# Reordering the prologue of a six-layer attention and FFN kernel: mask as bf16 bits, first weights in halves, one root for both sequences, ScalarE's table loaded first

## The chip, the cores and the metric

The kernel runs on the 8 cores of one Trainium2 chip, each with 2 of the 16 sequences and with no exchange between cores. The metric is the device time in microseconds of the slowest core. Before the change it is 491.56 us, the median of 3 runs (491.29 to 491.68).

## The reference

For each of 16 sequences x (256 x 128, float32):

```python
x = x + first_attention(layernorm(x))       # one head, q and k of 16 columns, causal mask, values = its input
y = layernorm(x)
for i in range(6):                          # DEPTH
    y = attn_layer(shift(y), Wqkv[i], ...) + y   # 16 heads of 64, l2-normed and rotated q, k; windows of 32
    y = ffn_layer(shift(y), ...) + y             # layernorm, 128 -> 2*341, gelu gate, 341 -> 128
x = x + y
```

`shift` moves the second half of the columns down by one token. A query of the window attention sees its own window of 32 and the one before, under a mask of 0 and -1e30.

## The kernel before, in words

Each core holds two sequences (B = 2) as four tiles of 128 tokens (NT = 4; TPB = 2 tiles of one sequence). Every engine has its own program, with an order written out by hand, and waits on counting semaphores.

The **prologue** (some 30 us) computes the first attention and both layernorms around it. SyncE's queue issues all loads in one run (L241 to L264): x, the identity, the first attention's weights, the causal mask `cmask`, `rot` and `qks` (rotary tables and scales), the window mask (L261, as float32, into the buffer of the squares), `vecs`, `centre`, and the output and FFN weights of layer 0. ScalarE's queue issues the 1536 KB of `wqkv` of layer 0 in one piece once x is there (L879).

- VectorE takes the statistics of x (`means`, L574), then for sequence 0 and again for sequence 1 an inverse root in ten small steps (`deviations`, L598) and the scaled rows (`normed`, L611, L614). It casts the identity (L625) and the window mask (L627) to bf16, and then, for r = 0 and 1, scales and masks the scores of the first attention and takes their maximum (L632, L634, L636). Later it adds the first attention to x (`add_first_attention`, L638, L647) and takes statistics, root and rows again.
- TensorE transposes the rows of sequence 0 and 1 (L305), projects q and k (L311), forms the scores (L316), transposes the probabilities (L323) and applies them (L329), each for both sequences in turn; `first_rows` (L333, L337) transposes the second layernorm. Before the first projection of layer 0 (L364) it waits for both casts and for `vecs` and `centre` (L342, L343).
- ScalarE copies the transposed rows (L884), adds the biases (L888), then copies four of six column groups of `wqkv` into `w_hi` (`split_weights`, L898), and only then takes the exponentials of both sequences (L906), each with the copy of the transposed probabilities behind it (L909). The other two groups follow `first_rows(0)`.
- GpSimd zeroes buffers (L1061 to L1067), multiplies `rot` and `qks` into the tables of layer 0 (`tables(0)`, L1086), waits for both maxima, and forms `w_lo` = raw - w_hi, two column groups at a time (L1076), the second two after the second layernorm of sequence 0 and the last two after that of sequence 1.

The **main part** walks 24 units (6 layers x 4 tiles), each in two halves of 8 heads, in a software pipeline over all engines. The change does not touch it; it starts when the first rows, `w_hi`, `w_lo` and the tables are there. A column group c is used by head half c // 3.

## Time and profile before

| what | value |
|---|---|
| median of 3 runs | 491.56 us |
| the profiled execution: time / span of its slowest core | 492.75 / 491.0 us |
| spans of the eight cores | 488.2 to 491.0 us |
| busy share of TensorE, VectorE, ScalarE, GpSimd | 91, 89, 81, 67% |
| first landing of x, on core 6 | 4.03 us |

The profiled execution is 1.75 us longer than the span of its slowest core: that much lies before the first and behind the last instruction. It is 1.19 us above the median of the runs. In the rows, a count like x4 merges neighbouring instructions of one kind, and the second number is the time from the first one's start to the last one's end. `f32` matmuls show as two instructions each. What stands in brackets is how long the engine was idle and what released it.

### The profile page before, as it was taken

How to read it: one execution, taken by the hardware profiler on the slowest of the kernel's cores; microseconds unless marked ns; L12 is line 12 of the kernel's file. 1: busy time of each engine (PE TensorE's matmuls, PEld its weight loads, DVE VectorE, ACT ScalarE, POOL GpSimd, SP SyncE). 2: the span in 40 equal slices, each digit the busy share in tenths (PEclk: the TensorE clock that was granted, in tenths of full speed). 3: DMA queues.
4: the chain of work that ended last, by engine and by line, in shares of the span. 5: the costliest groups of instructions: out<-in, count | busy, mean ns of one | idle time of the engine just before them, and what ended most of it. 6: DMA issues, size and time to landing. Idle time of an engine off the chain costs nothing.

```text
span 491.0 us, 14427 instructions; the slowest of 8 cores (488.2 to 491.0 us)
## 1 busy us (share of the span) xinstructions
PE 446.0 (91%) x5072; PEld 360.7 (73%) x5072; DVE 435.1 (89%) x1248; ACT 399.2 (81%) x774; POOL 327.8 (67%) x298
## 2 busy tenths in 40 slices
PE   2748798999999999999999999999999999999975
PEld 0426576887787787788888788788788778878873
DVE  4388999999999999999999999999999999999744
ACT  1534678988999989999989899989999989889851
POOL 4446778768678687687786886876867866666400
PEclk9977899999999999999999999999999999999988
DMA  7504011062001161101161100351100410110100
GB/s 189 177 1 161 12 46 34 19 200 86 24 23 34 31 229 45 46 2 33 46 214 45 45 15 20 88 189 30 44 18 18 131 33 3 44 33 4 50 5 13
DMA packets 19747, 30.47 MB, mean 62 GB/s; under 512 B 2142, under 2 KB 12380, under 8 KB 18908
## 3 DMA queue, kind: packets, MB, share of 16 engines
q1 hardware_dynamic: 19532, 27.97, 18.6%
q10 hardware_dynamic: 144, 1.57, 1.0%
q8 instruction: 42, 0.69, 0.6%
q14 instruction: 29, 0.24, 0.2%
HBM read 18.26 MB, written 0.26 MB: 38 GB/s over the span
## 4 chain that ended last, share of the span: by engine, by line
PE 30%; DVE 29%; POOL 16%; issue 13%; ACT 7%; DMA 4%; SPq 1%; DVEq 0%; ACTq 0%; POOLq 0%
POOL rotated L1114 10%; POOL rotated L1102 6%; PE bank L435 5%; PE bank L405 5%; DVE turned L696 4%; PE bank L364 4%; DVE ssq L701 4%; PE bank L386 3%; DVE rotated L684 3%; PE bank L365 3%; PE bank L371 3%; DVE total L754 3%; DMA squares<-in_wmask 3%; ACT squares L934 2%; PE bank L417 2%
## 5 line engine op out<-in xcount | busy, mean ns | idle before, releaser
L1114 POOL TENSOR_TENSOR rotated<-rotated,root_y 128x512 f32<-128x512 f32 x96 | 99.4, 1046 | 104.8 <-DVE root_y L596 101.3
L1102 POOL TENSOR_TENSOR rotated<-rotated,turned 128x512 f32<-128x512 f32 x96 | 123.2, 1284 | 0.5
L934 ACT ACTIVATE squares<-bank 128x512 f32<-128x512 f32 x96 | 56.7, 594 | 26.3 <-PE bank L371 26.3
L364 PE MATMUL bank<-w_lo,xs_hi 128*128 128x512 f32 x144 | 67.1, 466 | 5.9 <-DVE rotated L684 4.3
L386 PE MATMUL bank<-ident,rotated 128*128 128x128 f32 x384 | 59.8, 282 | 7.7 <-POOL rotated L1114 7.5
L684 DVE TENSOR_TENSOR rotated<-bank,tab 128x512 f32<-128x512 f32 x96 | 65.6, 683 | 1.2 <-ACT squares L934 0.5
L876 ACT ACTIVATE pt<-bank 64x512 f32<-64x512 f32 x96 | 56.9, 592 | 10.9 <-PE bank L417 8.5
L696 DVE TENSOR_TENSOR turned<-bank,tab 128x512 f32<-128x512 f32 x96 | 63.3, 681 | 0.5 <-ACT squares L934 0.4
L701 DVE TENSOR_REDUCE ssq<-squares 128x8 f32<-128x512 f32 x96 | 62.9, 677 | 0.0
L435 PEld LDWEIGHTS bank<-pt,vring 128*64 128x64 f32 x1536 | 50.9, 137 | 14.2 <-issue 11.8
L386 PEld LDWEIGHTS bank<-ident,rotated 128*128 128x128 f32 x384 | 43.5, 142 | 23.5 <-POOL rotated L1114 20.5
L876 ACT ACTIVATE qbd<-bank 64x512 f32<-64x512 f32 x96 | 56.7, 590 | 4.0 <-PE bank L386 1.1
L435 PE MATMUL bank<-pt,vring 128*64 128x64 f32 x1536 | 57.6, 226 | 2.0 <-ACT pt L876 2.0
L1106 POOL TENSOR_TENSOR probs<-probs,total 128x512 f32<-128x512 f32 x48 | 50.3, 1047 | 13.5 <-DVE total L757 13.5
L405 PEld LDWEIGHTS bank<-k_t,qbd 128*64 128x64 f32 x1536 | 48.7, 138 | 14.1 <-issue 14.1
L371 PE MATMUL bank<-w_hi,xs_lo 128*128 128x512 f32 x144 | 58.7, 435 | 0.0
L365 PE MATMUL bank<-w_hi,xs_hi 128*128 128x512 f32 x144 | 58.7, 407 | 0.0
L405 PE MATMUL bank<-k_t,qbd 128*64 128x64 f32 (+1 forms) x1536 | 55.3, 225 | 0.0
L1076 POOL TENSOR_TENSOR w_lo<-raw,w_hi 128x512 fp32r<-128x512 f32 x36 | 45.2, 1277 | 13.9 <-DVE vring L614 7.1
L481 PE MATMUL bank<-f_n,w 128*128 128x128 f32 (+1 forms) x288 | 50.3, 302 | 4.6 <-DVE f_n L774 1.0
L447 PE MATMUL bank<-ot,wo 128*128 128x128 f32 x384 | 51.5, 278 | 0.0
L447 PEld LDWEIGHTS bank<-ot,wo 128*128 128x128 f32 x384 | 49.2, 194 | 1.9
(111 smaller groups left out, 863.5 us busy)
## 6 DMA issues: line engine op xcount, KB each, us to landing
vring<-vring SPq DMA_DIRECT2D x48, 192.0 KB, 2.4
raw<-in_wqkv SPq DMA_DIRECT2D x5, 1536.0 KB, 7.9
wo<-in_wo SPq DMA_DIRECT2D x6, 512.0 KB, 5.6
w<-in_w SPq DMA_DIRECT2D x6, 341.0 KB
raw<-in_wqkv ACTq DMA_DIRECT2D x1, 1536.0 KB, 12.6
vring<-vring SPq DMA_DIRECT2D x24, 64.0 KB, 2.2
qks<-in_qks SPq DMA_DIRECT2D x6, 128.0 KB, 3.1
w<-in_w SPq DMA_DIRECT2D x6, 128.0 KB
```

The lines of the kernel that those rows point to most:

```text
L364: mm(dst[:], xh, w_lo[:, buf, cols], start=True, stop=False)
L365: mm(dst[:], xh, w_hi[:, buf, cols], start=False, stop=False)
L386: ins = transpose(bank[:, 128 * hp:128 * hp + 128], rotated[:, n % 2, s, 128 * hp:128 * hp + 128], ident[:])
L405: ins = mm(p_s[64 * p:64 * p + 64, at + skip:at + 2 * WIN], qbd[:, n % 2, hp, w, :, :].rearrange("p e t -> p (e t)"), k_t[:, slot, hp, WIN ...
L435: ins = mm(o[:, :, j, :], vring[:, n % RING_V, j, 128 * hp + DH * k:128 * hp + DH * k + DH], pt[:, n % 2, 2 * quad + j, p, :, WIN * k:WIN ...
L447: ins = mm(p_f[:, 0:TILE], wo[:, layer % 2, PAIRS * hh + k, :], ot[:, (CPU * u + hh) % RING_V, k, :], start=(hh == 0 and k == 0), stop=(hh ...
L684: v.tensor_tensor(rotated[:, n % 2, s, :].rearrange("p (h d) -> p h d", h=HPC), src, cos, ALU.mult).then_inc((W.rot_q, W.rot_k)[s], 1)
L696: v.tensor_tensor(turned[:, n % 2, s, :].rearrange("p (h x f) -> p h x f", h=HPC, x=2), swapped, sin, ALU.mult).then_inc((W.rot_q, W.rot_k ...
L701: v.tensor_reduce(ssq[:, n % 2, HPC * s:HPC * s + HPC], squares[:, n % 2, s, :].rearrange("p (h d) -> p h d", h=HPC), AX.X, ALU.add).then_ ...
L876: return A(dst, src, ACT.Copy)
L1102: gp.tensor_tensor(x, x, turned[:, n % 2, s, :], ALU.add).then_inc((W.add_q, W.add_k)[s], 1)
L1114: gp.tensor_tensor(x, x, root_y[:, n % 2, HPC * s:HPC * s + HPC].unsqueeze(2).to_broadcast([128, HPC, DH]), ALU.mult).then_inc((W.norm_q, ...
```

## The change

The window mask is made on the host as the upper 16 bits of its float32 values and loaded straight into the bf16 buffer, so it is half as large, and its cast on VectorE goes. `wqkv` of layer 0 comes in two halves, column groups 0 to 2 and 3 to 5, each with a semaphore; `rot` and `qks` are issued after the first half has landed, and the window mask, `vecs`, `centre` and the FFN loads after the second. VectorE takes one root over all four tiles in the first layernorm; the cast of the identity goes behind the maxima. ScalarE begins with a one-column copy, which draws the load of its table ahead of all else; its copies into `w_hi` are spread between the exponentials and the copies of the first attention. GpSimd makes the tables of layer 0 after the first two groups of `w_lo`. TensorE's instructions stay as they were, but for the semaphores of one wait.

```diff
--- before.py
+++ after.py
@@ -67,7 +67,9 @@
     m[:, :, :, :, 0] = np.where(a > b, MASKED, 0.0)[:, None, None, None]
     m[:, 0, :, 0, 0] = MASKED
     m[:, :, :, :, 1] = np.where(a < b, MASKED, 0.0)[:, None, None, None]
-    c["wmask"] = m[:, :, :, ORDER].reshape(128, TPB, 512).astype(np.float32)
+    m = m[:, :, :, ORDER].reshape(128, TPB, 512).astype(np.float32)
+
+    c["wmask"] = np.ascontiguousarray((m.view(np.uint32) >> 16).astype(np.uint16)).view(np.float32)
     half = np.arange(0, DH, 2, dtype=np.float32)
     inv_freq = (1.0 / 10000.0 ** (half / DH)).astype(np.float32)
     t = np.arange(S, dtype=np.float32)
@@ -187,7 +189,6 @@
         mean_var = area[:, 1740:1740 + 2 * NT].rearrange("p (t k) -> p t k", t=NT)
         wqk_t = area[:, 1640:1672].rearrange("p (s e) -> p s e", s=2)
         bqk = area[0:E, 1680:1682]
-        wmask_f = squares[:, 0]
         rooms = (flat(rotated, "p a b c -> p (a b c)"), flat(ot, "p a b c -> p (a b c)"))
         sets = []
         for r, room in enumerate(rooms):
@@ -200,7 +201,7 @@
             one.b_x, one.b_qk, one.b_sc, one.b_pt = ps[4 * r:4 * r + 4]
             sets.append(one)
 
-        names = """x_load id_load cload causal_load mask_load mload wload wo_load ffn_load qks_load out_done
+        names = """x_load first_load_0 first_load_1 id_load cload causal_load mask_load mload wload wo_load ffn_load qks_load out_done
             stats a_mean m_step a_normed a_tr a_trc a_qk a_qkc a_sc a_masked a_max a_exp a_rec
             a_ptr a_ptc a_av a_x1 y_normed y_tr x_first consts pool_zero
             w_hi_ready w_lo_ready tab_ready xs_hi_ready xs_lo_ready
@@ -243,8 +244,6 @@
             sp.dma_start(wqk_t, a["wqk_t"]).then_inc(W.cload, 16)
             sp.dma_start(bqk, a["bqk"]).then_inc(W.cload, 16)
             sp.dma_start(cmask, a["cmask"]).then_inc(W.causal_load, 16)
-            sp.dma_start(rot[:], a["rot"]).then_inc(W.qks_load, 16)
-
             def load_qks(layer):
                 sp.dma_start(qks[:, layer % 2], a["qks"][:, layer]).then_inc(W.qks_load, 16)
 
@@ -257,8 +256,11 @@
                              ).then_inc(W.ffn_load, 16)
                 sp.dma_start(w2[0:FCH[whole], k, whole], a["w2"][layer, 128 * whole:FF]).then_inc(W.ffn_load, 16)
 
+            sp.wait_ge(W.first_load_0, 16)
+            sp.dma_start(rot[:], a["rot"]).then_inc(W.qks_load, 16)
             load_qks(0)
-            sp.dma_start(wmask_f, a["wmask"]).then_inc(W.mask_load, 16)
+            sp.wait_ge(W.first_load_1, 16)
+            sp.dma_start(wmask[:].bitcast(F32), a["wmask"]).then_inc(W.mask_load, 16)
             sp.dma_start(vecs[:], a["vecs"]).then_inc(W.mload, 16)
             sp.dma_start(centre[:], a["centre"]).then_inc(W.mload, 16)
             load_ffn(0)
@@ -339,7 +341,8 @@
 
             first_rows(0)
 
-            pe.wait_ge(W.consts, 2)
+            pe.wait_ge(W.consts, 1)
+            pe.wait_ge(W.mask_load, 16)
             pe.wait_ge(W.mload, 16 * 2)
 
             turns = dict.fromkeys(("q", "p", "k", "v", "o", "hidden", "hidden_1", "hidden_2", "out"), 0)
@@ -597,10 +600,10 @@
 
             def deviations(k, r):
 
-                tiles = slice(TPB * r, TPB * r + TPB)
+                tiles = slice(TPB * r, TPB * r + TPB) if k else slice(0, NT)
                 s, y, t = (st[:, i, tiles] for i in (1, 2, 3))
-                before = ROOT * (B * k + r)
-                dve.wait_ge(W.a_mean, NT * k + TPB * r + TPB)
+                before = ROOT * (k + r)
+                dve.wait_ge(W.a_mean, NT * k + tiles.stop)
                 v.tensor_scalar(s, mean_var[:, tiles, 1], ROOT_SCALE, ROOT_SCALE * LN_EPS, ALU.mult, ALU.add
                                 ).then_inc(W.m_step, 1)
                 for step in range(1, ROOT):
@@ -618,13 +621,9 @@
             dve.wait_ge(W.x_load, 16)
             for r in range(B):
                 means(0, r)
+            deviations(0, 0)
             for r in range(B):
-                deviations(0, r)
                 normed(r).then_inc(W.a_normed, 1)
-            dve.wait_ge(W.id_load, 16)
-            v.tensor_copy(ident_b[:], ident[:]).then_inc(W.consts, 1)
-            dve.wait_ge(W.mask_load, 16)
-            v.tensor_copy(wmask[:], wmask_f).then_inc(W.consts, 1)
             dve.wait_ge(W.causal_load, 16)
             for r, k_ in enumerate(sets):
                 dve.wait_ge(W.a_sc, r + 1)
@@ -634,6 +633,8 @@
                 v.tensor_tensor(k_.sc, k_.sc, cmask[:, 1, :, :], ALU.add).then_inc(W.a_masked, 1)
                 dve.wait_ge(W.a_masked, 2 * r + 2)
                 v.tensor_reduce(k_.mx, k_.sc, AX.X, ALU.max, negate=True).then_inc(W.a_max, 1)
+            dve.wait_ge(W.id_load, 16)
+            v.tensor_copy(ident_b[:], ident[:]).then_inc(W.consts, 1)
 
             def add_first_attention(r):
 
@@ -875,8 +876,13 @@
             def copy(dst, src):
                 return A(dst, src, ACT.Copy)
 
+            act.wait_ge(W.pool_zero, 1)
+            copy(f_sq[:, 0:1], hid[:, 0, 0:1])
             act.wait_ge(W.x_load, 16)
-            act.dma_start(raw[:], a["wqkv"][0]).then_inc(W.wload, 16)
+            halves_of = "p (w h c) -> p w h c"
+            for h in range(CPU):
+                act.dma_start(raw[:].rearrange(halves_of, w=3, h=CPU)[:, :, h, :],
+                              a["wqkv"][0].rearrange(halves_of, w=3, h=CPU)[:, :, h, :]).then_inc((W.first_load_0, W.first_load_1)[h], 16)
 
             act.wait_ge(W.cload, 16 * 2)
             for r, k_ in enumerate(sets):
@@ -890,24 +896,41 @@
 
             def split_weights(layer, c):
 
-                wait(act, W.wload, 16 * (layer + 1))
+                if layer == 0:
+                    act.wait_ge((W.first_load_0, W.first_load_1)[c // 3], 16)
+                else:
+                    act.wait_ge(W.wload, 16 * layer)
                 wait(act, W.q_done, NT * CPU * (layer - 1))
                 wait(act, W.k_done, NT * CPU * (layer - 1))
                 wait(act, W.v_done, NT * CPU * (layer - 1))
                 cols = chunk_cols(c)
                 copy(w_hi[:, layer % 2, cols], raw[:, cols]).then_inc(W.w_hi_ready, 1)
 
-            early = 4
-            for c in range(early):
-                split_weights(0, c)
-            for r, k_ in enumerate(sets):
+            def first_exponents(r):
+
+                k_ = sets[r]
                 act.wait_ge(W.a_max, r + 1)
                 for t in range(TPB):
                     A(k_.sc[:, t, :], k_.sc[:, t, :], ACT.Exp, bias=k_.mx[:, t:t + 1],
                       accum_out=k_.sum[:, t:t + 1]).then_inc(W.a_exp, 1)
+
+            def first_probs(r):
+
+                k_ = sets[r]
                 act.wait_ge(W.a_ptr, r + 1)
                 copy(k_.pt, k_.b_pt[:].rearrange("p (k q) -> p k q", k=TPB)).then_inc(W.a_ptc, 1)
-            act.wait_ge(W.pool_zero, 6)
+
+            split_weights(0, 0)
+            split_weights(0, 1)
+            first_exponents(0)
+            split_weights(0, 2)
+            first_probs(0)
+            first_exponents(1)
+            split_weights(0, 3)
+            first_probs(1)
+            split_weights(0, 4)
+            split_weights(0, 5)
+            act.wait_ge(W.pool_zero, 7)
 
             def split_rows(u):
 
@@ -925,8 +948,6 @@
                     split_rows(TPB * r + t)
 
             first_rows(0)
-            for c in range(early, CHUNKS):
-                split_weights(0, c)
 
             def square(n, s):
                 wait(act, W.k_done if s else W.q_done, n + 1)
@@ -1058,6 +1079,7 @@
         def _(pool):
             gp = nc.gpsimd
 
+            gp.memset(hid[:, 0, :], 0.0).then_inc(W.pool_zero, 1)
             gp.memset(X[:, :, 0:1], 0.0).then_inc(W.pool_zero, 1)
             gp.memset(Y[:, :, 0:1], 0.0).then_inc(W.pool_zero, 1)
             gp.memset(k_t[:], 0.0).then_inc(W.pool_zero, 1)
@@ -1085,10 +1107,10 @@
                     scales = qks[:, layer % 2, k].unsqueeze(1).to_broadcast([128, TPB, 2, DH])
                     gp.tensor_tensor(tab[:, layer % 2, k], rot[:, k], scales, ALU.mult).then_inc(W.tab_ready, 1)
 
-            tables(0)
             pool.wait_ge(W.a_max, B)
             for c in range(2):
                 split_weights(0, c)
+            tables(0)
             pool.wait_ge(W.y_normed, 1)
             for c in range(2, 4):
                 split_weights(0, c)
```

## Rows read from the trace of the kernel before

**Rows 1.** The cores: span and mean granted TensorE clock of the slowest
```profile
core 6: 491.0 us, clock 0.975
```

**Rows 2.** Chain that ended last, 0 to 60 us, in order of time: start us, us, what
```profile
4.13 12.68 DMA squares<-in_wmask
```

**Rows 3.** Timeline, VectorE, core 6: start us, us, line, op, count [idle before <-releaser]
```profile
4.03 0.49 DVE L577 BATCH_NORM_STATS2 vring<-x_tok 128x6 f32<-128x128 f32 x2 [4.03 <-DMA x_tok<-in_x]
...
6.99 0.60 DVE L614 TENSOR_SCALAR vring<-x_tok,vring 128x128 f32<-128x128 f32 x2
...
9.28 0.60 DVE L614 TENSOR_SCALAR vring<-x_tok,vring 128x128 f32<-128x128 f32 x2
...
16.84 0.69 DVE L627 CAST wmask<-squares 128x1024 bf16<-128x1024 f32 x1 [6.82 <-DMA squares<-in_wmask]
17.45 0.68 DVE L632 TENSOR_TENSOR rotated<-bank,vring 128x512 f32<-128x512 f32 x1
...
24.76 0.61 DVE L647 SCALAR_TENSOR_TENSOR x_tok<-bank,rotated,x_tok 128x128 f32<-128x128 f32 x2 [3.06 <-PE bank L329]
```

**Rows 4.** Timeline, TensorE, core 6
```profile
7.73 0.66 PE L305 MATMUL bank<-ident,vring 128*128 128x128 f32 x2 [7.73 <-DVE vring L614]
9.94 0.69 PE L305 MATMUL bank<-ident,vring 128*128 128x128 f32 x2 [1.54 <-DVE vring L614]
10.56 1.89 PE L311 MATMUL bank<-rotated,vring 128*16 128x256 f32 x4
12.24 1.91 PE L311 MATMUL bank<-ot,vring 128*16 128x256 f32 x4
14.08 2.07 PE L316 MATMUL bank<-rotated 16*128 16x256 f32 x4
...
20.76 1.12 PE L323 MATMUL bank<-ident,rotated 128*128 128x128 f32 x4 [2.90 <-ACT rotated L906]
22.56 2.07 PE L329 MATMUL bank<-vring,rotated 128*128 128x128 f32 x8 [0.69 <-ACT rotated L876]
...
26.18 1.16 PE L329 MATMUL bank<-vring,ot 128*128 128x128 f32 x8 [0.69 <-ACT ot L876]
...
30.50 0.77 PE L364 MATMUL bank<-w_lo,xs_hi 128*128 128x512 f32 x1 [1.48 <-ACT xs_hi L876]
```

**Rows 5.** Timeline, ScalarE, core 6
```profile
8.48 1.28 ACT L876 ACT_TABLE_LOAD   x1 [8.48 <-PE bank L305]
9.78 0.38 ACT L876 ACTIVATE rotated<-bank 128x256 f32<-128x256 f32 x1
...
12.48 0.82 ACT L888 ACTIVATE rotated<-bank,vring 16x256 f32<-16x256 f32 x2 [1.43 <-PE bank L311]
...
16.63 2.19 ACT L876 ACTIVATE w_hi<-raw 128x512 fp32r<-128x512 f32 x4 [1.62 <-DMA raw<-in_wqkv]
19.61 0.51 ACT L906 ACTIVATE rotated<-rotated 128x256 f32<-128x256 f32 x1 [0.80 <-DVE rotated L636]
```

**Rows 6.** Timeline, GpSimd, core 6
```profile
13.55 1.40 POOL L1086 TENSOR_TENSOR tab<-rot,qks 128x256 f32<-128x256 f32 x2
21.70 2.50 POOL L1076 TENSOR_TENSOR w_lo<-raw,w_hi 128x512 fp32r<-128x512 f32 x2 [6.75 <-DVE ot L636]
28.60 2.50 POOL L1076 TENSOR_TENSOR w_lo<-raw,w_hi 128x512 fp32r<-128x512 f32 x2 [4.40 <-DVE vring L614]
```

**Rows 7.** DMA issues, 0 to 30 us: queue, count, KB each, us from issue to landing
```profile
raw<-in_wqkv ACTq DMA_DIRECT2D x1, 1536.0 KB, 12.6
vring<-in_cmask SPq DMA_DIRECT2D x1, 512.0 KB, 5.4
...
centre<-in_centre SPq DMA_DIRECT2D x1, 64.0 KB, 12.1
```

**Rows 8.** Timeline, TensorE, core 0, where the engine ran faster
```profile
13.32 1.13 PE L316 MATMUL bank<-rotated 16*128 16x256 f32 x4
```

**Rows 9.** Groups by line, whole span: loads of ScalarE's tables | busy us, mean ns
```profile
L964 ACT ACT_TABLE_LOAD x22 | 28.2, 1283 | 0.4
```

## Prediction, made before the changed kernel was run

> **What bounds the kernel now.** I first read the list of cores, since the metric is the slowest one: core 6 sets the profiled execution [rows 1]. The change edits the prologue alone, so I read the chain that ended last over the first 60 us. The reader is to see that for most of the first 17 us it is no computation: it is one load, the window mask, on its way from 4.13 us for 12.68 us [rows 2]. Then I read the timelines of the engines, to see what waits for that load and what would be late next.
>
> On VectorE [rows 3] the engine has nothing to do for 6.82 us and then casts the mask (16.84). Right behind it in program order stands the scaling of the first scores (17.45), which needs nothing of the window mask. On TensorE [rows 4] the scores of sequence 0 start at 14.08 and take 2.07 us. The probabilities' product ends at 22.56 + 2.07 = 24.63, and VectorE goes on at 24.76 [rows 3]: 0.13 us from an end on TensorE to VectorE. So the first scores were usable at 14.08 + 2.07 + 0.13 = 16.28, and the mask held VectorE 17.45 - 16.28 = 1.17 us longer. TensorE's own run, 10.56 to 16.28, is next in line behind the mask; its start hangs on ScalarE's table load and on the second root.
>
> **The change part by part**, on core 6, in order of time.
>
> *One root.* The rows of sequence 1 are now written right behind those of sequence 0: from about 7.50 instead of 9.28 (rows of sequence 0 begin at 6.99 and take 0.60 for two) [rows 3]. The single root costs no more than one of the two before; ten steps on four columns I take to last what they last on two, as both are far below the 0.60 us of two 128-column operations. TensorE starts the first pair of transposes at 7.73 and can start the next group 0.62 us after a pair (9.94 to 10.56) [rows 4]: second pair at 8.35, free at 8.97.
>
> *Table at once.* The load sits at 8.48 for 1.28 us, and the first copy starts at 9.78 [rows 5]. Moved into the first 4 us, where ScalarE has only to wait for x, it costs nothing; its cover is x, which lands at 4.03 [rows 3], and if that were gone, at most 1.28 us would come back. The copy then runs from 8.48 to 8.86, and the projections of q and k can start at 8.97 instead of 10.56. Either edit alone gives little: without the root the second transposes still stand at 9.94 in front; without the table the copy ends at 10.16, and the projections start at about 10.23, 0.33 us early. Together: 1.59 us.
>
> *TensorE to the first scores.* Two groups of projections at 12.24 - 10.56 = 1.68 us each, then 0.16 us (13.92 to 14.08) [rows 4]: scores of sequence 0 at 8.97 + 3.36 + 0.16 = 12.49. ScalarE's bias step comes 1.92 us after the first projection and takes 0.82 [rows 4, 5], so it ends at 11.71, in time. The scores reach VectorE at 12.49 + 2.07 + 0.13 = **14.69**.
>
> *No cast of the mask.* VectorE is free from 8.1 us on and starts at 14.69 instead of 17.45: **2.76 us**, made of 1.17 for the mask and 1.59 for root and table. `cmask` was issued first and took 5.4 us [rows 7]; it is there by about 8.
>
> *ScalarE's copies of the weights.* Two now stand between the biases and the exponentials: from 13.42 (the second bias step moves with TensorE), four took 2.19 us [rows 5], so two end at 14.5, if the first half of the weights is there. The exponentials are due at 19.61 - 2.76 = 16.85. The third copy (0.6 us) lies in the wait for the transposes of the probabilities, the fourth in the same wait of sequence 1. None delays anything; the cover of the two copies is the 2.1 us of VectorE's masking, and if it were gone they would cost 1.1 us.
>
> *The loads.* The half's landing has no row. `cmask` (512 KB) took 5.4 us, the whole of `wqkv` (1536 KB) 12.6 [rows 7]; by size, 768 KB are between, 7.2 us, so about 11.2 us, and less where rot, qks and masks no longer run beside it. That is the value I take. It costs something only if it lands after 16.85 - 1.1 = 15.7; the upper bound is the landing of the whole, which released ScalarE at 16.63 [rows 5]: a cost of 0.9 us. Lower bound: no cost, and no gain either. Rot and qks then land at the latest some 12.7 us [rows 2] after 11.2, at 24; the mask and centre are needed by the first projection, at 30.50 - 2.76 = 27.74 [rows 4].
>
> *GpSimd.* `tables(0)` took 1.40 us; `w_lo` ran 2.50 us from 21.70, and the next two groups began only at 28.60 [rows 6]. So 4.4 us lie free behind the first pair, and the tables go there. At 24 us for rot the tables would end by 25.4, before 28.60 - 2.76 = 25.84. The small memset put first takes far less than the 4 us before x. *VectorE's cast of the identity* goes into its idle 3 us ahead of 24.76 [rows 3]. All cost nothing.
>
> *Sum.* Everything from 17.45 on hangs on the chain through VectorE, ScalarE and TensorE, and moves as one, because the main part has no clock time of its own: 492.75 - 2.76 = 489.99 us for this execution. The runs stand 1.19 us lower, at 491.56: **488.8 us**. A measurement of this kernel can tell about 0.2%, 1.0 us, from no change.
>
> **The rivals.**
>
> *A. TensorE's clock is higher on every core.* In core 6 the scores took 2.07 us, in core 0 the same line took 1.13 [rows 8], about half, as at the upper of TensorE's two clock levels (2.4 and 1.2 GHz); the projections had kept the engine at work just before. With less idle time ahead of the scores and 1.1 us less behind them, more cores may rise in time. Where the slowest core does, 0.94 us more is gained: 487.9. Where the clock also holds over the shorter gap, the transposes and the product of sequence 0 go faster too: the product took 2.07 us for sequence 0 and 1.16 for sequence 1 [rows 4], another 0.9: 487.0. Against it: the time is that of the slowest core, and one of eight that stays low is enough. The Trainium skill (TensorE: Matmul & The Clock Gate, Part 1) says that the point of the rise varies from run to run of the same kernel; the traces of cores 0 and 6 agree.
>
> *B. Late first half.* It lands like the whole, at 16.6: 0.9 us lost, 489.7. For it: the same queue carries both halves. Against: far fewer bytes travel beside it.
>
> *C. The table is the wrong one.* The first load of before served copy, bias and exponential. If the early copy drew a set without the exponential, a second load of 1.28 us would stand before the first exponential, in part behind VectorE's masking: up to 488.8 + 1.3 = 490.1. Against: 22 loads belong to the exponentials of the main part [rows 9], each after a gelu, and none to those of the prologue; the first instruction is of the same kind as before. The Trainium skill (ScalarE: Activation LUTs, Table sets) says that cheap functions are in every set, so a copy alone does not name one; by its 2.66 us for a switch the result would be 491.5.
>
> *D. Slower: the loads behind the second half.* TensorE waits for the mask, `vecs` and `centre` in front of its first projection, due at 27.74. `centre` is issued some 1.3 us after the second half has landed, and took 12.1 us before [rows 7]. So the second half is free of cost until 27.74 - 12.1 - 1.3 = 14.3 us; after that each us is one lost. At 17.1 the whole gain is gone; if the halves, in three pieces of 2 KB per partition instead of one of 12 KB, landed only at 18.6, the cost would be 4.3 us: 493.1. For it: the whole landed at 16.6. Against: 12.1 us was its price with the whole of `wqkv` moving beside it; behind both halves few loads remain.
>
> **How the numbers follow.** Forecast 58%. A 24%, B 8%, C 3%, D 4%, and 3% for a gain that shrinks below 1 us in some other way (a landing of x or a clock that differs late in the run). Range: 486.9 (A in full) to 490.2 (B, plus half a microsecond for the spread of the runs). Faster by over 0.2%: forecast, A, B and most of C, 93%; within 0.2%: 4%; slower: 3%.
>
> **What would show it.** Right: no cast of the mask, first scaling on VectorE at 14.7 us (13.8 where TensorE's clock has risen), projections of q and k at 9.0, table load before 4 us, exponentials within 0.1 us of the first maximum, the addition of the first attention at 22.0, first projection of layer 0 at 27.7. Wrong: ScalarE waiting for the half in front of a weight copy, a table load at the first exponential, TensorE idle for a load ahead of its first projection, GpSimd waiting for `qks` past 25.8, or a main part that is longer than before by what the prologue saved.

## The result and the profile after

The changed kernel takes 490.46 us where the kernel before, beside it, takes 491.74: the ratio is 0.9973 [0.9966, 0.998], a gain of 1.3 us. Forecast were 2.8 us. Medians in this text are over all runs; ratios leave out those in which half of the cores ran at a lower clock and took some per cent longer. The profiled execution lasted 490.48 us, and its slowest core, core 3, spans 488.7. The eight spans, with the mean granted TensorE clock:

```profile
core 0: 486.1 us, clock 0.965
core 1: 487.7 us, clock 0.965
core 2: 485.4 us, clock 0.972
core 3: 488.7 us, clock 0.982
...
core 7: 485.8 us, clock 0.969
```

**The prologue** did what was forecast. All rows up to the experiments are of core 3, where x landed at 3.80 us. ScalarE's timeline answers to [rows 5]:

```profile
0.74 1.28 ACT L877 ACT_TABLE_LOAD   x1 [0.74 <-PEq L1201]
...
8.43 0.38 ACT L877 ACTIVATE rotated<-bank 128x256 f32<-128x256 f32 x1 [6.18 <-PE bank L307]
...
13.29 1.13 ACT L877 ACTIVATE w_hi<-raw 128x512 fp32r<-128x512 f32 x2
16.81 0.51 ACT L914 ACTIVATE rotated<-rotated 128x256 f32<-128x256 f32 x1 [2.39 <-DVE rotated L635]
```

The table is loaded once, at 0.74 us, and no load stands before the first exponential (16.81; forecast 16.85). The copies into `w_hi` start right behind the bias steps, with no bracket: the first half was there. SyncE's queue, whose issues wait for the halves, bounds their landings:

```profile
12.01 0.33 SPq L260 DMA_DIRECT2D rot<-in_rot  x1
...
14.01 0.33 SPq L263 DMA_DIRECT2D wmask<-in_wmask  x1
```

The first half had landed by 12.0 (forecast 11.2), the second by 14.0. The forecast called the second half free up to 14.3, with 12.1 us for `centre` behind it. Here the load of `centre`, issued at 14.86, took 3.4 us, so it was there some 9 us before the first projection. TensorE, against [rows 4]:

```profile
7.67 1.11 PE L307 MATMUL bank<-ident,vring 128*128 128x128 f32 x4 [7.67 <-DVE vring L617]
8.96 1.86 PE L313 MATMUL bank<-rotated,vring 128*16 128x256 f32 x4 [0.18 <-ACT rotated L877]
...
12.46 2.07 PE L318 MATMUL bank<-rotated 16*128 16x256 f32 x4
...
27.93 0.77 PE L367 MATMUL bank<-w_lo,xs_hi 128*128 128x512 f32 x1 [1.47 <-ACT xs_hi L877]
```

Projections of q and k at 8.96 (forecast 8.97), scores at 12.46 (12.49). VectorE, against [rows 3]:

```profile
14.64 0.69 DVE L631 TENSOR_TENSOR rotated<-bank,vring 128x512 f32<-128x512 f32 x1 [6.61 <-PE bank L318]
...
21.95 0.61 DVE L648 SCALAR_TENSOR_TENSOR x_tok<-bank,rotated,x_tok 128x128 f32<-128x128 f32 x2 [2.93 <-PE bank L331]
```

The cast of the mask is gone, and the releaser is now the scores themselves: 14.64 (14.69), and 21.95 (22.0) for the addition. The first projection of layer 0 starts at 27.93 on this core, the latest of the eight. Before, the latest was at 30.64 (core 0; core 6 has 30.50 [rows 4]). The gain of the latest is 2.71 us, where 2.76 were forecast. The two numbers stand for different things: the forecast was for core 6, from 30.50 to 27.74 with x at 4.03, and core 3 comes to 27.93 with x at 3.80. Counted from x it is 0.42 us late. Some 0.2 of that lie ahead of the addition, and 0.24 behind it, where core 3 took 5.98 us to the projection and core 6 had taken 5.74.

**The main part** gave half of it back. To measure it by itself I take the scalings of `rotated` by GpSimd, one per block of q or k and the same in every kernel, and the time from the 9th to the 89th, called *the middle* from here on; it leaves out the prologue and the drain, which differ from core to core. On core 3 of the kernel before:

```profile
72.70 1.04 POOL L1114 TENSOR_TENSOR rotated<-rotated,root_y 128x512 f32<-128x512 f32 x1 [1.79 <-DVE root_y L596]
...
430.40 1.04 POOL L1114 TENSOR_TENSOR rotated<-rotated,root_y 128x512 f32<-128x512 f32 x1 [2.85 <-DVE root_y L596]
```

and on core 3 of the changed one:

```profile
70.94 1.04 POOL L1136 TENSOR_TENSOR rotated<-rotated,root_y 128x512 f32<-128x512 f32 x1 [1.79 <-DVE root_y L599]
...
430.08 1.04 POOL L1136 TENSOR_TENSOR rotated<-rotated,root_y 128x512 f32<-128x512 f32 x1 [2.84 <-DVE root_y L599]
```

357.70 us before, 359.14 after. The medians over the cores are 357.8 and 359.12, and no core of either is further than 0.12 from its median, whatever its TensorE clock. So the same work, with the same instructions in the same order, takes 1.3 us longer, on every core alike. That and the 2.71 make -1.4 us, against -1.3 between the medians of the runs. That these agree so well is partly luck, as the **drain**, from the 89th scaling to the end, differs too. Between the two profiled executions the time fell by 2.27 us, since the drain of the slowest core took 58.60 us (core 3) and 59.57 before (core 6). Over both profiles of the changed kernel it takes 57.4 to 59.6 us by core; in the first, TensorE's granted clock fell from full speed to half 6.2 to 6.3 us before the end on the four cores with the shortest (57.5 to 57.6), and 10.4 us before it on cores 1 and 5 (58.8).

Where? Against the kernel before, the changed one falls back in steps, given here at the times of core 3: 0.34 us near 74 us, 0.35 near 174, 0.27 near 208, and 0.2 near 410; 0.27 near 276 and 0.3 near 309 are regained but for 0.07 and 0.09. VectorE's timeline names three of these places, with a releaser that never appears on this engine in the kernel before:

```profile
173.21 0.20 DVE L758 RECIPROCAL total<-total 128x8 f32<-128x8 f32 x1
173.67 1.29 DVE L697 TENSOR_TENSOR turned<-bank,tab 128x512 f32<-128x512 f32 x2 [0.26 <-issue]
...
208.00 0.69 DVE L685 TENSOR_TENSOR rotated<-bank,tab 128x512 f32<-128x512 f32 x1 [0.19 <-issue]
...
309.06 0.69 DVE L697 TENSOR_TENSOR turned<-bank,tab 128x512 f32<-128x512 f32 x1 [0.28 <-issue]
```

The same pair of instructions in the kernel before, on the same core:

```profile
174.60 0.20 DVE L757 RECIPROCAL total<-total 128x8 f32<-128x8 f32 x1
174.72 1.28 DVE L696 TENSOR_TENSOR turned<-bank,tab 128x512 f32<-128x512 f32 x2
```

0.12 us from start to start before, 0.46 after: the engine waited for nothing that the profile shows, it only did not start. The three stand on all eight cores, in both profiles of the changed kernel, at the same three instructions. In VectorE's program they are the recorded instructions number 571, 699 and 1083, counted from 0: 128 and 384 apart.

The other two steps of VectorE lie on the same grid, though no row names them "issue":

```profile
275.46 0.28 DVE L719 TENSOR_SCALAR ssq<-ssq 128x16 f32<-128x16 f32 x1
276.05 0.18 DVE L588 TENSOR_SCALAR root_y<-ssq 128x17 int32<-128x17 int32 x1 [0.30 <-DVE ssq L719]
...
410.02 0.35 DVE L782 SCALAR_TENSOR_TENSOR hid<-bank,vecs,hid 128x128 f32<-128x128 f32 x1
410.49 0.17 DVE L588 TENSOR_SCALAR root_y<-ssq 128x16 int32<-128x16 int32 x1
```

In the kernel before, the same pairs start 0.32 and 0.27 us apart, and here 0.59 and 0.47. The second of the later pair is number 1467. In the earlier pair it is the wait between the two, number 955, that comes 0.35 us late. So the five are 571, 699, 955, 1083 and 1467, all a multiple of 128 apart, and what they leave behind, 0.35, 0.27, 0.07, 0.09 and 0.2, makes VectorE's 1.0 us.

The distance of the first three, and the fact that the change makes this program ten instructions shorter (1727 recorded before, 1717 after: nine for the second root, one for the mask's cast) and GpSimd's one longer (458, 459: the memset), gave the theory of the experiments.

**Theory P (place).** An engine gets its instructions in blocks of equal count. At the end of a block the next may not be there at once, which costs 0.2 to 0.5 us where the engine is the one all others wait for, and nothing where it has slack. Adding or taking away an instruction in the prologue moves every such boundary in the main part. **Rivals:** *traffic*, the loads in their new order and times disturb the main part; *start*, the main part runs slower because it starts earlier, in another phase of its pipeline; *content*, something that the change does otherwise, the root over four columns or ScalarE's and TensorE's part, costs time later on.

### The profile page after: what moved, and what is told of

Read it like the earlier page. It is cut to its first block, busy times and chain, and to the rows that moved or that the text cites. A ratio compares the mean times of both kernels' runs of the same rounds, so it can differ in the third digit from the quotient of the medians.

```text
span 488.7 us, 14421 instructions; the slowest of 8 cores (485.2 to 488.7 us)
## 1 busy us (share of the span) xinstructions
PE 446.3 (91%) x5072; PEld 360.7 (74%) x5072; DVE 431.9 (88%) x1238; ACT 399.0 (82%) x775; POOL 327.6 (67%) x299
## 4 chain that ended last, share of the span: by engine, by line
PE 33%; DVE 28%; POOL 18%; issue 13%; ACT 6%; DMA 1%; DVEq 1%; POOLq 0%; ACTq 0%
POOL rotated L1136 11%; POOL rotated L1124 7%; PE bank L408 6%; PE bank L438 6%; PE bank L367 4%; DVE turned L697 4%; DVE ssq L702 3%; PE bank L368 3%; PE bank L389 3%; PE bank L374 3%; DVE rotated L685 3%; DVE total L755 3%; ACT squares L955 3%; PE bank L420 2%; DVE hid L782 2%
## 5 line engine op out<-in xcount | busy, mean ns | idle before, releaser
L438 PEld LDWEIGHTS bank<-pt,vring 128*64 128x64 f32 x1536 | 50.9, 137 | 14.3 <-issue 11.8
L408 PEld LDWEIGHTS bank<-k_t,qbd 128*64 128x64 f32 x1536 | 49.4, 139 | 14.3 <-issue 14.3
L438 PE MATMUL bank<-pt,vring 128*64 128x64 f32 x1536 | 57.6, 226 | 2.0 <-ACT pt L877 2.0
```

The costliest lines, as they stand in the source:

```text
L408: ins = mm(p_s[64 * p:64 * p + 64, at + skip:at + 2 * WIN], qbd[:, n % 2, hp, w, :, :].rearrange("p e t -> p (e t)"), k_t[:, slot, hp, WIN ...
L438: ins = mm(o[:, :, j, :], vring[:, n % RING_V, j, 128 * hp + DH * k:128 * hp + DH * k + DH], pt[:, n % 2, 2 * quad + j, p, :, WIN * k:WIN ...
```

## Experiments

Times are medians with the ratio to the kernel before of the same chip, "middle" is the median over the cores, and recorded instructions are given for VectorE / GpSimd.

**The change again**, to have the small difference twice.

> The changed kernel itself, beside the other three on one chip. Both theories: about 1.3 us under the kernel before (ratio 0.9973). In its trace the first projection of layer 0 starts near 27.7 us on most cores, 2.5 to 3 us earlier than before, while from there to the end it takes some 1.3 us longer than the kernel before.

490.11 against 491.76, 0.9962 [0.995, 0.9975]; middle 359.17. The result stands: 1.3 us in the first comparison and 1.7 in this one (1.9 by the ratio), and the longer middle with it.

**The mask alone**, in the kernel before:

```diff
-    c["wmask"] = m[:, :, :, ORDER].reshape(128, TPB, 512).astype(np.float32)
+    m = m[:, :, :, ORDER].reshape(128, TPB, 512).astype(np.float32)
+    c["wmask"] = np.ascontiguousarray((m.view(np.uint32) >> 16).astype(np.uint16)).view(np.float32)
...
-            sp.dma_start(wmask_f, a["wmask"]).then_inc(W.mask_load, 16)
+            sp.dma_start(wmask[:].bitcast(F32), a["wmask"]).then_inc(W.mask_load, 16)
...
-            dve.wait_ge(W.mask_load, 16)
-            v.tensor_copy(wmask[:], wmask_f).then_inc(W.consts, 1)
```

> The kernel before with the mask as bf16 bits loaded straight, cast and its wait gone, all else as it was. My sum: VectorE starts on the first scores 1.17 us earlier on a core whose TensorE clock stays low (2.4 to 3 us where it has risen), so the addition of the first attention comes 1.2 us or more earlier than before. With theory P the time itself can move by 1 us more or less than that, as VectorE's program loses one or two instructions.

490.56 against 491.76, 0.9974 [0.9965, 0.9984]; middle 357.88 (1726 / 458). The latest first projection is at 29.31, 1.3 us earlier than before, and 1.2 us (1.3 by the ratio) are in the time: next to nothing is given back. VectorE on core 5:

```profile
15.92 0.69 DVE L631 TENSOR_TENSOR rotated<-bank,vring 128x512 f32<-128x512 f32 x1 [6.25 <-PE bank L316]
```

It now waits for the scores instead of the mask, as the prediction's 1.17 us had it. The mask alone is worth about as much as the whole change, whose ratios were 0.9973 and 0.9962. One step of 0.28 us shows here too, at number 827 of VectorE, and all but 0.08 of it is regained. On core 3:

```profile
239.25 0.18 DVE L717 TENSOR_SCALAR ssq<-ssq 128x16 f32<-128x16 f32 x1 [0.45 <-DVE ssq L700]
```

**Root and table alone**, in the kernel before: the one root over four tiles and the one-column copy with its memset.

```diff
+            deviations(0, 0)
             for r in range(B):
-                deviations(0, r)
                 normed(r).then_inc(W.a_normed, 1)
...
+            act.wait_ge(W.pool_zero, 1)
+            copy(f_sq[:, 0:1], hid[:, 0, 0:1])
...
+            gp.memset(hid[:, 0, :], 0.0).then_inc(W.pool_zero, 1)
```

> The kernel before with one root over both sequences and ScalarE's table load at the start, but the mask loaded and cast as before. My sum: projections of q and k start near 9.0 instead of 10.3 to 10.6 us, and VectorE still waits for the mask: scaling of the first scores at 16.2 to 17.5 as before, no gain in the prologue. Rival: half a microsecond or more is gained before the addition of the first attention. With theory P the time can still differ by up to 1.5 us, all of it in the main part.

492.99 against 491.76, 1.0023 [1.0014, 1.0032]: slower. The projections of q and k do start at 8.85 to 9.16, but behind them stands the mask:

```profile
17.09 0.69 DVE L627 CAST wmask<-squares 128x1024 bf16<-128x1024 f32 x1 [8.99 <-DMA squares<-in_wmask]
```

So the 1.59 us of root and table exist only once the mask's 1.17 are taken, as the prediction had it: they lie behind the mask. What makes it slower is the middle: 358.21 (1718 / 459), 0.4 more than before; another 0.1 lies at the latest addition (25.01, 24.91 before). Not all of the 1.2 us is accounted for by these two. VectorE has 1718 instructions here, one more than the changed kernel, and shows none of the three gaps. It does show a late start at number 955, of which 0.07 us remain. On core 3:

```profile
277.35 0.18 DVE L718 TENSOR_SCALAR ssq<-ssq 128x16 f32<-128x16 f32 x1 [0.45 <-DVE ssq L701]
```

That speaks against every account in which the root's shape costs time by itself.

**Ten instructions back on VectorE**, in the changed kernel, in idle time ahead of the first scores:

```diff
+            for k in range(10):
+                v.tensor_copy(pad[:, k:k + 1], x_tok[:, 0, k:k + 1])
             dve.wait_ge(W.causal_load, 16)
```

> The changed kernel with ten one-column copies on VectorE in the prologue, where that engine waits for the first scores. VectorE's program before the main part is then as long as in the kernel before (it is ten instructions shorter in the changed one). Theory P, place of the code: the main part's extra 1.3 us come from the places at which VectorE goes without a next instruction for 0.2 to 0.3 us, which moved by ten instructions. It expects about 1.2 us less than the changed kernel, 2.5 to 2.8 us under the kernel before (ratio near 0.9945), and no idle time put down to issue on VectorE at the three instructions that show it now. Rival Q, something that the earlier start collides with (loads, clock): the copies lie in idle time and change nothing; time as the changed kernel.

489.64 against 491.76, 0.9957 [0.9943, 0.997]; middle 358.16 (1727 / 459). Ten more instructions make the kernel's middle 1.0 us shorter, and the three gaps are gone. The loads, the time at which the main part starts and all that the change does are those of the changed kernel, so traffic, start and content fall as causes of this part. The time gains only 0.5 us against the change again, where 1.2 were expected, and the two intervals overlap: what is shown is the middle. The time hangs on the core whose prologue and drain are longest, and the drain is 58.1 to 59.6 us by core here, with a median of 58.8, where the two profiles of the changed kernel have 57.7 and 58.2.

**Ten more, and the other engines restored**: besides the ten, the memset is gone (the early copy reads a column of `X` that is zeroed anyway), TensorE's wait has its old number of instructions, and two pairs of weight copies on ScalarE are one instruction each (its recorded count stayed at 1263, with 1261 before, so that ScalarE's place was in truth not restored).

```diff
-            copy(f_sq[:, 0:1], hid[:, 0, 0:1])
+            copy(f_sq[:, 0:1], X[:, 0, 0:1])
...
-            gp.memset(hid[:, 0, :], 0.0).then_inc(W.pool_zero, 1)
```

> The changed kernel with all four engines' programs as long ahead of the main part as in the kernel before: ten copies added on VectorE, on ScalarE two pairs of weight copies merged into one instruction each, on GpSimd the zeroing that served the early copy taken out, on TensorE the mask's wait merged into that of the other loads. Theory P: the middle of the run (from GpSimd's ninth to its 89th scaling of rotated) takes 357.8 us as in the kernel before, against 359.1 in the changed kernel and 358.2 with VectorE's ten alone; time about 0.3 us under that of the ten alone, 2.5 us or a little more under the kernel before (ratio 0.9945 to 0.995). Rival Q: 358.2 stays, since it is the earlier start that costs the rest.

489.08 against 492.09, 0.9932 [0.9914, 0.995]; middle 357.80 (1727 / 458), the value of the kernel before. All of the middle's 1.3 us is back.

**The same places in the kernel before**: 118 one-column copies on VectorE, since 1727 + 118 = 1717 + 128.

```diff
+            for k in range(0, 90):
+                v.tensor_copy(pad[:, k:k + 1], ident[:, k:k + 1])
             dve.wait_ge(W.mask_load, 16)
...
+            for k in range(90, 118):
+                v.tensor_copy(pad[:, k:k + 1], ident[:, k:k + 1])
```

> The kernel before with 118 one-column copies on VectorE in idle time of the prologue. 118 more is the same as ten fewer if VectorE's program is fetched in pieces of 128 instructions. Theory P: the prologue stays within 0.3 us, but the middle of the run grows from 357.8 to some 358.7 to 359.1 us, with idle time put down to issue at the same three instructions as in the changed kernel; time about 1.0 us over the kernel before (ratio 1.002). Rival Q: the middle of the run stays at 357.8.

493.84 against 492.09, 1.0034 [1.0022, 1.0046]; middle 358.82 (1845 / 458). Core 3:

```profile
175.17 0.20 DVE L762 RECIPROCAL total<-total 128x8 f32<-128x8 f32 x1
175.63 1.29 DVE L701 TENSOR_TENSOR turned<-bank,tab 128x512 f32<-128x512 f32 x2 [0.26 <-issue]
...
209.96 0.69 DVE L689 TENSOR_TENSOR rotated<-bank,tab 128x512 f32<-128x512 f32 x1 [0.18 <-issue]
```

The same three instructions of the main part, with the same gaps, in a kernel that has none of the change: its middle is 1.0 longer. Of the 1.75 us, 0.6 are the prologue's (latest first projection 31.23), where at most 0.3 were expected. This run bears most: a period of 128, read from three places of one kernel, held in another. The two other late places come back too, each 128 further on in the program: numbers 1083 and 1595, for 955 and 1467.

**The load in one piece**, all else as changed:

```diff
-            for h in range(CPU):
-                act.dma_start(raw[:].rearrange(halves_of, w=3, h=CPU)[:, :, h, :],
-                              a["wqkv"][0].rearrange(halves_of, w=3, h=CPU)[:, :, h, :]).then_inc((W.first_load_0, W.first_load_1)[h], 16)
+            act.dma_start(raw[:], a["wqkv"][0]).then_inc(W.first_load_0, 16)
```

with SyncE's two waits gone and all loads issued in one run.

> The changed kernel with the weights of layer 0 in one piece and SyncE's loads in a row as in the kernel before. My sum: the whole lands near 16 us, two weight copies then end near 17.5 and hold the first exponentials, so the addition of the first attention comes 0.3 to 1.0 us later than in the changed kernel (20.2 to 22.0 us there). Rival: no difference, the halves bring nothing.

492.14 in one run; middle 359.18 (1717 / 459). ScalarE on core 3:

```profile
17.73 1.15 ACT L875 ACTIVATE w_hi<-raw 128x512 fp32r<-128x512 f32 x2 [4.84 <-DMA raw<-in_wqkv]
18.78 0.49 ACT L909 ACTIVATE rotated<-rotated 128x256 f32<-128x256 f32 x1
```

The exponentials start 2.0 us later than in the changed kernel (16.81), more than I had expected, and the addition at 23.91 instead of 21.95. Not all cores lose as much: their additions start between 20.97 and 23.91. So the halves are what keeps much of the rest's gain. The middle is as long as with halves and their order: the loads' order is ruled out as the cause of the longer middle.

**TensorE's wait alone** restored to one instruction fewer:

```diff
-            pe.wait_ge(W.mask_load, 16)
-            pe.wait_ge(W.mload, 16 * 2)
+            pe.wait_ge(W.mload, 16 * 3)
```

> The changed kernel with TensorE's wait for the mask merged into the one for the other loads, one instruction less on TensorE. Both theories: middle of the run 359.1 us as in the changed kernel, within 0.1. If it falls by more, TensorE's place in the code matters too.

490.69 in one run; middle 359.17. TensorE's place plays no part in the middle.

**GpSimd's memset alone** taken out, as in the restored kernel.

> The changed kernel with one instruction less on GpSimd alone: no zeroing for the early copy on ScalarE, which reads the zeroed border of X instead. Theory P: the 0.35 us between the ten copies alone (358.15) and all four restored (357.80) is GpSimd's, so the middle of the run falls from 359.15 to about 358.8 us. Rival: it was ScalarE's merged weight copies, and the middle stays at 359.15.

490.61 in one run; middle 358.81 (1717 / 458), 0.35 less. The instruction costs 0.35 us of the middle, though it runs at 0.73 us, in idle time, for 0.20 us. In every kernel with 459 instructions on GpSimd one instruction of its main part, number 64, starts 0.33 us late, and in none with 458. No run put another instruction in the memset's stead, so a period for GpSimd is not shown.

**Both: ten copies on VectorE, no memset on GpSimd.**

> The changed kernel with VectorE's ten copies and GpSimd's one instruction less, ScalarE and TensorE as changed. Theory P with GpSimd: middle of the run 357.8 us, time as with all four restored, 2.6 to 3.1 us under the kernel before (ratio 0.993 to 0.995). Rival, ScalarE's place matters: 358.15.

488.38 against 492.25, 0.9929 [0.9916, 0.9943]; middle 357.79 (1727 / 458). This is the best kernel: 3.9 us faster than the kernel before (3.5 by the ratio), and 1.7 to 2.1 us below the changed one, which took 490.11 and 490.46 in its comparisons. That is more than the middle's 1.3 us, and the gain over the kernel before is more than the 2.5 us of its latest first projection (28.13). In the profiles its cores end closer together, 485.4 to 486.4 us, where those of the changed kernel end at 485.2 to 488.7; why is not shown. Where the 0.35 us went shows GpSimd's timeline on core 0. With the memset (ten copies alone):

```profile
71.28 1.27 POOL L1127 TENSOR_TENSOR rotated<-rotated,turned 128x512 f32<-128x512 f32 x1
73.04 1.04 POOL L1139 TENSOR_TENSOR rotated<-rotated,root_y 128x512 f32<-128x512 f32 x1 [0.48 <-POOL rotated L1127]
```

and without it:

```profile
71.32 1.28 POOL L1126 TENSOR_TENSOR rotated<-rotated,turned 128x512 f32<-128x512 f32 x1
72.75 1.04 POOL L1138 TENSOR_TENSOR rotated<-rotated,root_y 128x512 f32<-128x512 f32 x1
```

From start to start 1.76 and 1.43 us. The profile puts the first down to GpSimd itself; it is the step near 74 us of the changed kernel.

**Another place: 64 copies** instead of ten, otherwise as the best kernel.

> As the one with ten copies and one instruction less on GpSimd, but with 64 copies on VectorE: 54 places further along. Theory P: another set of instructions falls on the places where VectorE goes without a next one, so the middle of the run differs from 357.8 us, by up to 1.5 us upwards, and hardly downwards. Rival Q, the number of added copies itself does the good: 357.8 or less.

488.77 in one run; middle 357.84 (1781 / 458). The boundaries are now as far as a period of 128 allows from those of the changed kernel, 1781 - 1717 = 64, and the middle loses nothing. I had expected more. The one late start found, of 0.16 us at 460 us, is number 1723, again on the grid and behind the middle. So of five places on VectorE (1717, 1718, 1726, 1727, 1781) four are nearly harmless, and that of 1717 hurts.

**24 copies on ScalarE**, on top of the best kernel, in its wait for the first transposes.

> As the one with ten copies on VectorE and one instruction less on GpSimd, with 24 one-column copies on ScalarE while it waits for the first transposes. Theory P for ScalarE too: the middle of the run moves away from 357.8 us by 0.2 us or more. Rival: ScalarE has slack at such places, and it stays within 0.1.

488.33 in one run; middle 357.78. At this place ScalarE has slack. Other shifts of it were not run.

The middles side by side, from all runs:

| VectorE's recorded instructions | GpSimd 458 | GpSimd 459 |
|---|---|---|
| 1727, 1726 or 1781 | 357.8 (before), 357.88, 357.80, 357.79, 357.84, 357.78 | 358.16 (ten copies) |
| 1718 | not run | 358.21 (root and table) |
| 1717, or 1845 = 1717 + 128 | 358.81 (no memset), 358.82 (118 copies) | 359.12, 359.17, 359.18, 359.17 |

The first and the last row differ by 1.0 us, the columns by 0.35, and within a field the values lie within 0.1. Set beside the kernel before, instruction by instruction, all the other profiles show one pattern between 82 and 465 us: wherever VectorE needs over 0.1 us more from one start to the next (median of the cores), the late instruction is number 59 plus a multiple of 128, or, at 957 and 1085, it is the first one behind a wait that has such a number.

## Why the prediction was wrong

*What bounds the kernel, one root, table at once, TensorE to the first scores, no cast of the mask:* right in the mechanism, each mark from the projections up to the addition within 0.05 us on core 3, and shown by parts. That closeness is partly luck: core 3 had x 0.23 us ahead of the forecast's 4.03, so that counted from x these marks are some 0.2 us late, from the root on (first transposes 3.87 behind x, 3.70 on core 6 of [rows 3, 4]). The one root has to wait for the statistics of all four tiles, which the first of two roots had not. In the parts: the mask alone gives 1.2 us, root and table alone nothing in the prologue.

*ScalarE's copies, the loads, GpSimd's tables:* right in their effect. The first half came some 0.8 us later than taken (12.0, 11.2), within its cover. The cover of the second half was put at 14.3, far too early, as `centre` took 3.4 us and not 12.1. The tables started at 21.36, behind the first `w_lo`, with the next group at 25.79. The price of a late first half, bounded at 0.9 us in the prediction, was too low: with the load in one piece the exponentials of core 3 came 2.0 us later.

*Rival A* came true on most cores of the first profile: where the clock had risen the first scaling started at 12.88 to 14.06 and the first projection at 25.95 to 27.35. The slowest core was one that had stayed low, as the prediction held against the rival. Which cores stay low changes from run to run: in the profile of the change only core 3 did, in that of the second run cores 2, 5 and 7 (first scaling at 14.42 to 14.57). The prediction's two rows, of cores 0 and 6 in one execution, could not show that the rise varies from run to run; the two profiles do, with the first scaling of core 2 at 12.88 in one and 14.57 in the other.

*B, C and D* did not happen: no wait for the half, no second table load, no idle time of TensorE for a load ahead of the first projection.

*The sum is the step that failed:* "Everything from 17.45 on hangs on the chain through VectorE, ScalarE and TensorE, and moves as one, because the main part has no clock time of its own". The prologue's term was right in size (2.71 of 2.76, with the luck named above). The main part, costed at nothing, cost 1.3 us. Of that, 1.0 is the ten instructions less on VectorE, and 0.35 "the small memset put first", which I costed at nothing by its short duration. Likewise "the single root costs no more than one of the two before" was true of its time and not of its place. The sum with both terms is 492.75 - 2.71 + 1.3 = 491.3 for a profiled execution, 1.2 less for the median: 490.2, beside the 490.46 and 490.11 measured. The profiled execution itself took 490.48, 0.9 less than that sum, and the drain, no term of it, took 1.0 less on the slowest core. What sets the drain, and why the best kernel gained about 1 us more than its latest first projection shows, stays open. The sign of the step could not have been read from the trace of before: one instruction more (1718 instead of 1717) has none of the three gaps.

What is shown: the count of VectorE's instructions ahead of the main part changes its time by 1.0 us, with a period of 128; one memset more on GpSimd changes it by 0.35 us; the two add up; and neither the loads' order nor TensorE's program plays a part in the middle. What is inferred is that the gaps are the fetching of instructions. For it speaks the queue that the profile names so. After:

```profile
q8 instruction: 42, 0.69, 0.6%
q14 instruction: 28, 0.23, 0.2%
```

and in the kernel with 118 more on VectorE:

```profile
q14 instruction: 29, 0.24, 0.2%
```

0.23 MB in 28 packets is 8 KB each, and those of q8 are 16 KB. It has 28 in every kernel with 1717 or 1718 instructions on VectorE, and 29 in every one with 1726 to 1845. Counting on from number 1083 in steps of 128 gives boundaries at 1723 and 1851: 1717 and 1718 lie below the first, 1726 to 1845 between the two. The packets also come when they should: on core 3 of the changed kernel one of q14 starts at 208.64, 276.50, 309.68 and 411.12, 0.62 to 0.64 us behind numbers 699, 955, 1083 and 1467, and one 2.1 us behind number 571. VectorE's program passes 13 such places, so that, at one packet for each, the 28 are not all its own. The Trainium skill (Runtime: NRT & Kernel Launch, Instruction fetch mechanics) says that an engine's instruction memory is refilled in blocks of 16 KiB, 256 instructions, by a queue that the engine drives itself, at a cost that is mostly hidden. The trace agrees that there are blocks; the 8 KB packets and the period of 128 on VectorE differ from that size, and the measurement decides. The cost was not hidden at five places on VectorE, where an instruction came 0.19 to 0.36 us late, nor, if GpSimd's late start is of the same kind, at one there (0.33 us). Open stays why these boundaries show and others (827, 1211, 1339 and 1595 in the changed kernel) do not.

## What to carry to other kernels

Where engines run without slack, removing or adding even one instruction in a prologue can move the rest of a program by a microsecond; a change worth 1 or 2 us should be measured with the main part timed by itself, between two marks that every version has. If the main part grew though nothing in it changed, look for short idle times put down to issue, compare starts with an older trace for those that no row names, and shift the program by a few cheap instructions in an idle stretch: here ten copies and one memset less brought the middle's 1.3 us back, about half of what the prologue had gained. When several waits stand behind one another, as mask, root and table here, price them together: root and table alone gave nothing, and the mask alone gave 1.2 us.

## What the hardware showed that I had not expected

The gaps themselves, above. And short VectorE instructions that last as long as a GpSimd one beside them. The changed kernel, core 6, VectorE and then GpSimd:

```profile
74.57 0.19 DVE L719 TENSOR_SCALAR ssq<-ssq 128x16 f32<-128x16 f32 x1
74.80 1.22 DVE L588 TENSOR_SCALAR root_y<-ssq 128x17 int32<-128x17 int32 x1
76.05 0.18 DVE L590 TENSOR_TENSOR root_t<-root_y 128x17 f32<-128x17 f32 x1
```

```profile
74.69 1.30 POOL L1124 TENSOR_TENSOR rotated<-rotated,turned 128x512 f32<-128x512 f32 x1
```

An instruction that takes 0.18 us elsewhere took 1.22 and ended, at 76.02, within 0.03 of GpSimd's end (75.99). An instruction of over 1 us in these steps stands three times on each core, all before 80 us. The kernel before has three as well, the last of them on L718 for 1.1 us, so it is no part of the difference. The Trainium skill (SBUF — State Buffer, SBUF: two separate sides) says that the two engines share a pair of ports, which, for some forms of VectorE's instructions, whichever starts first holds to its end. The row agrees with that, though no run here was made to show it.
